# Four transposes of a twelve-layer decoder moved to other banks or other places in their engine's order

## The chip, the cores and the metric

The kernel runs on one core of a Trainium2 chip. The metric is device time in microseconds (us) of one execution, median of several runs. The core has TensorE (the profile's PE for matrix products and PEld for their weight loads), VectorE (DVE), ScalarE (ACT), GpSimd (POOL) and SyncE (SP, which only issues transfers). TensorE writes to PSUM, eight banks of 512 floats in each of 128 partitions; VectorE and ScalarE read it from there. Each engine works its own queue in order, and semaphores tie the queues together.

## What is computed

The reference is a pre-norm decoder of depth 4: 16 sequences of 128 tokens with 128 features, and in each layer a self-attention, a cross-attention and a feed-forward part, each added to the residual `x`. Three kinds of part matter here:

- The cross-attentions of layers 1 and 3 (16 heads of 8 features): `softmax(q k^T / sqrt(8)) v`, with biases on q, k, v and the output, no mask.
- The self-attention of layer 1 (16 heads of 64 features): a windowed causal softmax in each head, then the heads' attention weights are mixed with a 16x16 matrix before they meet the values.
- The feed-forward part of layer 3: product-key retrieval. For each of 8 heads the 8 best of 32 x-keys and of 32 y-keys are found, their 64 sums are ranked, the best 8 name experts out of 1024, and each chosen expert contributes `gelu(x . key_in) * softmax weight * key_out`.

```python
s, i = jax.lax.top_k(sim, k)
all_scores = (sx[..., :, None] + sy[..., None, :]).reshape(b, n, h, k * k)
scores, pk = jax.lax.top_k(all_scores, k)
o = jax.nn.gelu(o, approximate=False) * jax.nn.softmax(scores, axis=-1)
```

## The kernel before

The whole decoder is one program of stages that follow one another, each with its own tiles, banks and semaphores. `NB` is 16: a block is one sequence. Inside a stage a loop over turns is written out by hand for each engine, and the order of the calls in that loop is the order of that engine's queue.

**Plain cross layers** (`narrow_attention`, called with neither `causal` nor `keyed` for L1x and L3x; the same function serves L0x with `keyed` and L0f with `causal`). The PSUM tiles are S (two banks, scores by query), B (four banks, scores by key), Q (one bank: columns 0 to 255 receive the weighted values and the sums) and G (one bank for projections). TensorE's turn t (L1806) is: first half of the scores of block t (L1714), projections of block t+1 (L1734 to L1736), `turn_peak(t-1)`, `back(t-1)`, second half of the scores (L1714), `phase`, `values(t-2)` (L1793, L1797). The softmax's maxima per query come from VectorE (L1912, split in L1918 and L1921). `turn_peak` (L1718) transposes them with TensorE into the first 128 columns of B's bank 0; ScalarE copies the result to `peakT` (L1891) after the three copies of the projections (L1833, L1840, L1850). `back` (L1738) computes `k^T q` in four matmuls (L1757), one for each group of 32 rows r = 0 to 3, each into its own bank of B, and subtracts the maxima with sixteen more (L1762). Because bank 0 holds the transposed maxima until ScalarE has copied them, the order is r = 1, 2, 3, then a wait for `peak_ready`, then r = 0. In the trace a float matmul is two records. The exponentials (L1862) follow, then the values, then VectorE's reciprocal (L1926) and product (L1928), which read bank Q.

**Mixed heads** (`mixed_attention`, L1a). A block is two steps, n = 2b + j, j = 0 or 1, each for eight heads. The banks are S (2), T (2, transposed weights), R (2), G and Y. TensorE's step n (L1402): `turn(n-2)` (L1338, into T), `scores(n)` (L1349, S), `query(n+2)` (L1365, G), `gathered(n-2)` (L1386, R), `project(n-4)` (L1396, Y), `key(n+2)` (L1372, G) and, in steps with j = 1, `norm(b+2)` (L1378): the normalised block is transposed into bank G. G is shared, so `free` (L1354) makes each user wait until ScalarE has copied what the one before left: `q_ready`, `k_ready`, `zs_ready`. ScalarE copies in the same order: keys (L1445), then the norm (L1453).

**Retrieval** (`expert_retrieval`, L3f). A turn t handles selection for block t and, with b = t - 2, eight pairs of heads' grids p = 0 to 7 for block b. TensorE per pair: `logits(p+1)` (L3403, bank pair A), `grids(p+1)` (L3413, bank pair B), `turn(p)` (L3423, transposes of the gated grid into W). ScalarE takes the exponential of A (L3495), VectorE gates it with B (L3566, `gated`, two buffers). `grids(p+1)` waits until VectorE has read B for pair p, and `turn(p)` waits for `gated` of pair p. Between the pairs stand `project(b-1)` (L3455) at p = 0, `levels(t-1)` (L3445) at p = 2 and `similar(t+1)` (L3432, L3436) at p = 4. VectorE's queue holds, after each `gated`: at p = 0 `weigh(b-1, 1)` (L3543) and two selection steps (L3574, L3576), at p = 1 the addition to `x` (L3582) and L3585, at p = 2 L3589 to L3601, at p = 3 L3604 and L3606, at p = 4 `weigh(b, 0)` (L3543) and L3613, at p = 5 and 6 L3548.

```python
                    if has(nxt[0]):
                        logits(*nxt)
                        grids(*nxt)
                    if has(b):
                        turn(b, p)
                    if p == 0 and has(b - 1):
                        project(b - 1)
```

## Time and profile before

| what | value |
|---|---|
| median of 3 runs (lowest, highest) | 3126.98 us (3120.69, 3127.68) |
| the profiled execution's own time | 3130.36 us |
| its span, first to last instruction | 3128.5 us |
| mean granted TensorE clock, share of full speed | 0.936 |
| busy: PE / PEld / DVE / ACT / POOL | 2713.6 / 1940.2 / 2060.5 / 1197.2 / 1156.1 us |

A windows row gives its stretch and length, then busy time and instruction count of PE, PEld, DVE, ACT and POOL, the granted clock, the DMA share and GB/s. The times of every engine are busy times over the whole span; the stages have different limits, so what a change in one of them is worth is read from that stage's own rows. A timeline row gives start, duration, engine, line, operation, output and inputs with their shapes, how many instructions were merged, and in brackets how long the engine sat idle before and what ended that.

### The profile page before, as it was taken

The page shows a single profiled execution, that of the slowest core. Times are in us where ns is not written, and L with a number is a line of the kernel's source. Part 1 is how long each engine was busy: PE and PEld are TensorE (multiplying, and loading weights), DVE is VectorE, ACT ScalarE, POOL GpSimd, SP SyncE. Part 2 cuts the span into 40 slices and gives each one's busy share as a digit, 9 for nine tenths or more (in the row PEclk, how much of TensorE's full clock was granted, in tenths as well). Part 3 has the DMA queues.
Part 4 walks back from the last instruction along what each step waited for, and adds up shares of the span by engine and source line. Part 5 has one row for each costly group of instructions (what it writes and reads, how often), then busy time and mean ns, then how long its engine had stood idle before and what let it go on. Part 6 is the DMA issues. An engine that isn't in the chain of part 4 may idle for free. (4 is left out here: it accounts for less than half of the span.)

```text
span 3128.5 us, 60986 instructions
## 1 busy us (share of the span) xinstructions
PE 2713.6 (87%) x22428; PEld 1940.2 (62%) x22444; DVE 2060.5 (66%) x5008; ACT 1197.2 (38%) x2402; POOL 1156.1 (37%) x1401
## 2 busy tenths in 40 slices
PE   7589597989998979999999798798897597888888
PEld 6467365547776746666787576534797375455555
DVE  3288564237774656565677696398867555599995
ACT  3233132415553432221566365201600133566664
POOL 1186652104443400000455454176502533345552
PEclk9899698989999989999999799799998688899999
DMA  1100000000002033333100100020096000000000
GB/s 62 40 2 2 29 2 2 0 5 1 1 1 85 2 77 99 97 100 95 40 2 2 66 8 4 14 49 0 15 263 159 37 2 2 1 1 1 1 2 14
DMA packets 47906, 108.49 MB, mean 35 GB/s; under 512 B 5632, under 2 KB 10256, under 8 KB 46096
## 3 DMA queue, kind: packets, MB, share of 16 engines
q1 hardware_dynamic: 47632, 104.80, 11.5%
q8 instruction: 176, 2.88, 0.4%
q14 instruction: 98, 0.80, 0.1%
HBM read 99.00 MB, written 5.78 MB: 33 GB/s over the span
## 5 line engine op out<-in xcount | busy, mean ns | idle before, releaser
L3377 POOL TENSOR_TENSOR L3f_spots<-L3f_spots,L3f_value 128x256 bf16<-128x256 bf16 x256 | 168.6, 693 | 169.1 <-DVE L3f_spots L3548 169.1
L3495 ACT ACTIVATE L3f_expd<-L3f_A,L3f_offset 128x512 f32<-128x512 f32 x256 | 162.2, 684 | 91.1 <-PE L3f_A L3403 89.1
L3566 DVE SCALAR_TENSOR_TENSOR L3f_gated<-L3f_B,L3f_expd 128x1024 f32<-128x1024 f32 x128 | 156.5, 1223 | 45.7 <-ACT L3f_expd L3495 38.8
L2435 DVE TENSOR_TENSOR L1f_h<-L1f_gate,L1f_up_ps 128x512 f32<-128x512 f32 x132 | 90.8, 688 | 134.6 <-ACT L1f_gate L2340 115.5
L2308 PEld LDWEIGHTS L1f_y<-weights,L1f_h 128*128 128x128 f32 x1056 | 137.9, 193 | 63.0 <-issue 56.3
L2340 ACT ACTIVATE L1f_gate<-L1f_gate_ps 128x512 f32<-128x512 f32 x132 | 78.9, 598 | 242.0 <-PE L1f_gate_ps L2294 241.8
L3423 PE MATMUL L3f_W<-ident,L3f_gated 128*128 128x128 f32 x1024 | 141.9, 282 | 0.9 <-DVE L3f_gated L3566 0.9
L2308 PE MATMUL L1f_y<-weights,L1f_h 128*128 128x128 f32 x1056 | 138.7, 276 | 4.1 <-DVE L1f_h L2446 4.1
L2294 PE MATMUL L1f_gate_ps<-zT,weights 128*128 128x512 f32 x264 | 137.1, 602 | 0.0
L2296 PE MATMUL L1f_up_ps<-zT,weights 128*128 128x512 f32 x264 | 136.4, 599 | 0.0
L2935 PE MATMUL L2f_values_up<-weights,L2f_values_src 128*128 128x512 f32 x256 | 126.2, 619 | 9.4 <-DVE L2f_values_weighed L2950 9.4
L3026 PE MATMUL L2f_out_y<-weights,L2f_out_h 128*128 128x128 f32 x1024 | 125.4, 285 | 7.1 <-DVE L2f_out_h L3012 6.9
L3423 PEld LDWEIGHTS L3f_W<-ident,L3f_gated 128*128 128x128 f32 x1024 | 111.4, 142 | 31.3 <-issue 30.2
L3026 PEld LDWEIGHTS L2f_out_y<-weights,L2f_out_h 128*128 128x128 f32 x1024 | 122.5, 193 | 10.0 <-DVE L2f_out_h L3012 8.4
L3012 DVE TENSOR_TENSOR L2f_out_h<-weights,L2f_out_share 128x512 f32<-128x512 f32 x128 | 88.4, 692 | 44.7 <-DMA L2f_out_share<-head_shares 36.8
L3403 PE MATMUL L3f_A<-L3f_pickb,L3f_thirds 64*128 64x512 bf16 x768 | 106.6, 384 | 5.1 <-ACT L3f_expd L3495 5.0
L1557 POOL TENSOR_TENSOR L1a_pr<-L1a_pr,L1a_rz 128x512 f32<-128x512 f32 x64 | 66.5, 1040 | 93.8 <-DVE L1a_rz L1520 93.4
L2935 PEld LDWEIGHTS L2f_values_up<-weights,L2f_values_src 128*128 128x128 f32 x256 | 43.8, 190 | 91.1 <-DVE L2f_values_weighed L2950 75.7
L1688 POOL TENSOR_TENSOR L0f_root<-L0f_ms,mhalf 128x32 f32<-128x32 f32 x16 | 86.9, 5433 | 29.7 <-DVE L0f_ms L1952 29.7
L1253 POOL TENSOR_TENSOR L2a_pr<-L2a_pr,L2a_rz 128x512 f32<-128x512 f32 x64 | 65.2, 1039 | 78.6 <-DVE L2a_rz L1213 78.6
L2446 DVE TENSOR_TENSOR L1f_h<-L1f_h,L1f_share 128x512 f32<-128x512 f32 x128 | 87.3, 685 | 10.2 <-DMA L1f_share<-shares 10.2
L1253 POOL TENSOR_TENSOR L2x_pr<-L2x_pr,L2x_rz 128x512 f32<-128x512 f32 x64 | 65.2, 1040 | 71.1 <-DVE L2x_rz L1213 71.1
(667 smaller groups left out, 7265.7 us busy)
## 6 DMA issues: line engine op xcount, KB each, us to landing
L1f_share<-shares SPq DMA_DIRECT2D x128, 256.0 KB, 3.5
L2f_out_share<-head_shares SPq DMA_DIRECT2D x128, 256.0 KB, 7.0
weights<-in_w_L_ffn SPq DMA_DIRECT2D x1, 6432.0 KB, 18.0
weights<-in_w_L_ffn SPq DMA_DIRECT2D x1, 4644.0 KB, 14.4
head_shares<-L2f_values_turnedw SPq DMA_DIRECT2D x16, 256.0 KB, 5.1
weights<-in_w_L_ffn SPq DMA_DIRECT2D x1, 2837.0 KB, 10.4
weights<-in_w_L_attn SPq DMA_DIRECT2D x1, 2180.5 KB, 7.9
weights<-in_w_L_attn SPq DMA_DIRECT2D x1, 2112.0 KB, 8.1
```

The source lines that it names most:

```text
L1253: nc.gpsimd.tensor_tensor(pr[:, u % RING, :, :], pr[:, u % RING, :, :], rz[:, u % 4, :].unsqueeze(2).to_broadcast([P, 4, P]), ALU.mult).th ...
L2294: nc.tensor.matmul(Gp[n % 2][:, :], w["gate"][:, cols], src, start=True, stop=True).then_inc(gate_full, 1)
L2296: nc.tensor.matmul(Up[n % 2][:, :], w["up"][:, cols], src, start=True, stop=True).then_inc(up_full, 1)
L2308: last = nc.tensor.matmul(Y[g % 2][:, part(j)], h[:, (n - LAG) % RING, part(j)], w["down"][:, part(c)], start=(c == 0 and j == 0), stop=(c ...
L2435: v.tensor_tensor(h[:, n % RING, :], gate[:, n % SRING, :], Up[n % 2][:, :], ALU.mult).then_inc(product_ready, 1)
L2935: nc.tensor.matmul(banks[r % ring][:, 0:cols], src[:, br, :], w[:, h * cols:(h + 1) * cols], start=True, stop=True).then_inc(full, 1)
L3026: last = nc.tensor.matmul(Y[grp % 2][:, part(j)], h[:, n % RING, part(j)], w["down"][:, part(c)], start=(c == 0 and j == 0), stop=(c == CH ...
L3377: nc.gpsimd.tensor_tensor(spots[:, g, :, :], spots[:, g, :, :], value[:, g, :].unsqueeze(1).to_broadcast([P, nk, K]), ALU.mult).then_inc(s ...
L3403: last = nc.tensor.matmul(A[:, i, :], thirds[rows, b % 4, third, p % 4, :], pickb[rows, half(p)], start=(third == 0), stop=(third == 2))
L3423: last = nc.tensor.matmul(W[p // 4][:, part(c)], gated[:, p % 2, i, part(c)], consts["ident"][:, :], start=(p % 4 == 0 and i == 0 and c == ...
L3495: nc.scalar.activation(expd[:, p % 2, i, :], A[:, i, :], ACT.Exp, bias=offset[:, b % 2, h:h + 1]).then_inc(exp_ready, 1)
L3566: v.scalar_tensor_tensor(gated[:, p % 2, :, :], B[:, :, :], K + 0.5, expd[:, p % 2, :, :], ALU.is_gt, ALU.mult).then_inc(gated_ready, 1)
```

## The change

In the plain cross layers (`beside` is false) the maxima are transposed into columns 256 to 383 of bank Q; `back` issues all four row groups in order and waits for `peak_ready` after them; the transpose waits for `on_ready`, `values` for `peak_ready`. In the mixed heads the norm is transposed into T's bank 0, ahead of `key`, ScalarE copies it ahead of the keys, G's users no longer wait for `zs_ready`, and `turn` waits for it. In the retrieval `turn` of pair p - 1 stands between `logits(p+1)` and `grids(p+1)`, `project` moves from p = 0 to p = 2, and on VectorE `weigh(.., 1)` from p = 0 to p = 1, the addition to `x` from p = 1 to p = 3, `weigh(.., 0)` from p = 4 to p = 5.

```diff
 mixed_attention, TensorE
                     wait(pe, prT_ready, u - 1)
+                    if k == 0:
+                        wait(pe, zs_ready, bounded((n + 2) // J + 2, NB))
...
-            def free(qs, ks, ns):
+            def free(qs, ks):
                 wait(pe, q_ready, bounded(qs, END))
                 wait(pe, k_ready, bounded(ks, END))
-                wait(pe, zs_ready, bounded(ns, NB))
...
             def norm(b, n):
-                free(n + 1, n + 1, b)
+                wait(pe, prT_ready, 2 * (n - 2) + 1)
                 pe.wait_ge(normal_ready, b + 1)
-                nc.tensor.transpose(G[:, 0:P], normal[:, b % KEPT, :], consts["ident"][:, :]).then_inc(norm_full, 1)
+                nc.tensor.transpose(T[0][:, 0:P], normal[:, b % KEPT, :], consts["ident"][:, :]).then_inc(norm_full, 1)
...
+                if j == J - 1 and seq(b + 2):
+                    norm(b + 2, n)
                 if inside(n + J):
                     key(n + J)
-                if j == J - 1 and seq(b + 2):
-                    norm(b + 2, n + J)
 mixed_attention, ScalarE
+                if j == J - 1 and seq(b + 2):
+                    take_norm(b + 2)
                 if inside(n + J):
                     take_projected(n + J, k_full, kT, k_ready)
-                if j == J - 1 and seq(b + 2):
-                    take_norm(b + 2)
 narrow_attention
+    beside = causal or keyed is not None
+        turned_peak = B[:, 0, 0:P] if beside else Q[:, 2 * P:3 * P]
...
             def turn_peak(b):
                 pe.wait_ge(split_ready, 2 * b + 2)
-                wait(pe, exp_ready, b * SIDE)
-                nc.tensor.transpose(B[:, 0, part(0)], peak[...],
+                if beside:
+                    wait(pe, exp_ready, b * SIDE)
+                else:
+                    wait(pe, on_ready, b - 1)
+                    if b == 0 and folded:
+                        pe.wait_ge(shift_ready, 1)
+                nc.tensor.transpose(turned_peak, peak[...],
...
             def back(b):
-                order = list(range(1, SIDE)) + [0]
+                order = list(range(1, SIDE)) + [0] if beside else range(SIDE)
+                if not beside:
+                    wait(pe, exp_ready, b * SIDE)
...
                 for r in order:
-                    if r == 0:
-                        pe.wait_ge(peak_ready, b + 1)
                     nc.tensor.matmul(B[:, r, :], kT[rows(r), b % 3, :],
...
+                pe.wait_ge(peak_ready, b + 1)
                 for j in range(SIDE):
...
             def values(b):
...
-                if b == 0 and folded:
+                if beside and b == 0 and folded:
                     pe.wait_ge(shift_ready, 1)
+                if not beside:
+                    wait(pe, peak_ready, min(b + 2, NB))
 expert_retrieval, TensorE
                         logits(*nxt)
+                    gone = (b, p - 1) if p else (b - 1, PAIR - 1)
+                    if has(gone[0]):
+                        turn(*gone)
+                    if has(nxt[0]):
                         grids(*nxt)
-                    if has(b):
-                        turn(b, p)
-                    if p == 0 and has(b - 1):
+                    if p == 2 and has(b - 1):
                         project(b - 1)
 expert_retrieval, VectorE (calls of weigh and the addition to x)
                     if p == 0:
-                        if has(b - 1):
-                            weigh(b - 1, 1)
...
                     if p == 1:
                         if has(b - 1):
-                            dve.wait_ge(y_full, b)
-                            v.tensor_tensor(x[:, b - 1, :], x[:, b - 1, :], X[:, 0:P], ALU.add).then_inc(added, 1)
+                            weigh(b - 1, 1)
...
+                    if p == 3 and has(b - 1):
+                        dve.wait_ge(y_full, b)
+                        v.tensor_tensor(x[:, b - 1, :], x[:, b - 1, :], X[:, 0:P], ALU.add).then_inc(added, 1)
...
                     if p == 4:
-                        if has(b):
-                            weigh(b, 0)
...
+                    if p == 5 and has(b):
+                        weigh(b, 0)
```

## Rows read from the trace of the kernel before

**Rows 1.** Windows of four stretches: mixed heads, first plain cross layer, retrieval, one retrieval turn.

```profile
699.00:959.00 260.00, 244.28 (x1881) 196.81 (x1881) 188.03 (x419) 137.25 (x263) 113.55 (x125) 0.99 0.01 1
985.00:1110.00 125.00, 122.33 (x2007) 92.21 (x2011) 73.44 (x141) 51.54 (x150) 48.79 (x71) 1.00 0.02 9
2700.00:3125.00 425.00, 374.48 (x2975) 235.56 (x2974) 362.02 (x1382) 256.90 (x403) 191.60 (x269) 0.99 0.00 1
2867.40:2892.82 25.42, 22.82 (x186) 14.53 (x186) 23.60 (x94) 15.95 (x26) 12.88 (x19) 1.00 0.01 2
```

**Rows 2.** Timeline of one turn of the first plain cross layer.

```profile
1041.09 0.29 DVE L1928 TENSOR_TENSOR L1x_onT<-L1x_Q,L1x_rz 128x128 f32<-128x128 f32 x1
...
1041.71 0.14 PEld L1721 LDWEIGHTS L1x_B<-ident,L1x_peak 128*128 128x128 f32 x1
...
1042.03 0.30 PEld L1757 LDWEIGHTS L1x_B<-L1x_qT,L1x_kT 32*128 32x128 f32 x6 [0.17 <-issue]
...
1042.69 0.29 ACT L1891 CAST L1x_peakT<-L1x_B 128x128 fp32r<-128x128 f32 x1
...
1043.03 0.18 PEld L1757 LDWEIGHTS L1x_B<-L1x_qT,L1x_kT 32*128 32x128 f32 x1 [0.69 <-ACT L1x_peakT L1891]
...
1043.56 0.59 PE L1757 MATMUL L1x_B<-L1x_qT,L1x_kT 32*128 32x512 f32 x1
...
1044.47 0.97 PEld L1714 LDWEIGHTS L1x_S<-L1x_kT,L1x_qT 64*128 64x128 f32 x16
```

**Rows 3.** The same timeline, the layer's last turn that turns maxima.

```profile
1102.56 0.14 PEld L1721 LDWEIGHTS L1x_B<-ident,L1x_peak 128*128 128x128 f32 x1 [0.20 <-DVE L1x_peak L1921]
...
1103.69 0.29 DVE L1928 TENSOR_TENSOR L1x_onT<-L1x_Q,L1x_rz 128x128 f32<-128x128 f32 x1
```

**Rows 4.** Timeline of the mixed heads, end of a step with j = 1.

```profile
822.57 0.97 PEld L1372 LDWEIGHTS L1a_G<-L1a_zs,weights 128*128 128x128 f32 x8
...
823.78 0.59 ACT L1445 COPY L1a_kT<-L1a_G 128x512 f32<-128x512 f32 x1 [2.04 <-PE L1a_G L1372]
...
824.43 0.14 PEld L1378 LDWEIGHTS L1a_G<-ident,L1a_normal 128*128 128x128 f32 x1 [0.88 <-issue]
...
824.80 0.27 ACT L1453 COPY L1a_zs<-L1a_G 128x128 f32<-128x128 f32 x1 [0.44 <-PE L1a_G L1378]
```

**Rows 5.** Timeline of the retrieval, pairs 0 to 4 of one block.

```profile
2871.10 1.23 DVE L3566 SCALAR_TENSOR_TENSOR L3f_gated<-L3f_B,L3f_expd 128x1024 f32<-128x1024 f32 x1 [1.16 <-ACT L3f_expd L3495]
...
2873.53 1.86 PEld L3455 LDWEIGHTS L3f_X<-weights,L3f_hw 128*128 128x128 f32 x16
...
2875.51 0.33 PEld L3403 LDWEIGHTS L3f_A<-L3f_pickb,L3f_thirds 64*128 64x128 bf16 x6
...
2877.92 1.23 DVE L3566 SCALAR_TENSOR_TENSOR L3f_gated<-L3f_B,L3f_expd 128x1024 f32<-128x1024 f32 x1
...
2880.34 2.06 PEld L3445 LDWEIGHTS L3f_Y<-identb,L3f_spots 128*128 128x128 bf16 x32
...
2882.27 1.23 DVE L3566 SCALAR_TENSOR_TENSOR L3f_gated<-L3f_B,L3f_expd 128x1024 f32<-128x1024 f32 x1
...
2882.47 0.33 PEld L3403 LDWEIGHTS L3f_A<-L3f_pickb,L3f_thirds 64*128 64x128 bf16 x6
...
2883.34 1.27 ACT L3495 ACTIVATE L3f_expd<-L3f_A,L3f_offset 128x512 f32<-128x512 f32 x2 [0.17 <-PE L3f_A L3403]
...
2884.70 1.23 DVE L3566 SCALAR_TENSOR_TENSOR L3f_gated<-L3f_B,L3f_expd 128x1024 f32<-128x1024 f32 x1 [0.38 <-ACT L3f_expd L3495]
```

**Rows 6.** The same timeline, last block, where VectorE has no selection work left.

```profile
3113.03 1.23 DVE L3566 SCALAR_TENSOR_TENSOR L3f_gated<-L3f_B,L3f_expd 128x1024 f32<-128x1024 f32 x1 [0.45 <-issue]
...
3114.63 0.86 PEld L3423 LDWEIGHTS L3f_W<-ident,L3f_gated 128*128 128x128 f32 x8 [0.23 <-issue]
...
3117.87 1.23 DVE L3566 SCALAR_TENSOR_TENSOR L3f_gated<-L3f_B,L3f_expd 128x1024 f32<-128x1024 f32 x1 [1.05 <-ACT L3f_expd L3495]
```

**Rows 7.** Timeline at the start of the mixed heads, at the lower granted clock.

```profile
687.68 1.78 PEld L1365 LDWEIGHTS L1a_G<-L1a_zs,weights 128*128 128x128 f32 x8 [0.71 <-ACT L1a_zs L1453]
```

More of the change, by code:

```diff
@@ L1362, in query @@
                 pe.wait_ge(zs_ready, b + 1)
-                free(n, n, b + 1)
+                free(n, n)
                 for c in range(4):
@@ L1369, in key @@
                 b, j = divmod(n, J)
-                free(n + 1, n, b + 1)
+                free(n + 1, n)
                 for c in range(4):
@@ L1452, in take_norm @@
                 wait(act, half_done, J * (b - KEPT + 1))
-                nc.scalar.copy(zs[:, b % KEPT, :], G[:, 0:P]).then_inc(zs_ready, 1)
+                nc.scalar.copy(zs[:, b % KEPT, :], T[0][:, 0:P]).then_inc(zs_ready, 1)
             for n in steps:
@@ L1719, in turn_peak @@
                 pe.wait_ge(split_ready, 2 * b + 2)
-                wait(pe, exp_ready, b * SIDE)
-                nc.tensor.transpose(B[:, 0, part(0)], peak[:, b % 2, :, :].rearrange("p r c -> p (r c)"),
+                if beside:
[4 more added lines that the diff above has]
+                        pe.wait_ge(shift_ready, 1)
+                nc.tensor.transpose(turned_peak, peak[:, b % 2, :, :].rearrange("p r c -> p (r c)"),
                                     consts["ident"][:, :]).then_inc(peak_full, 1)
@@ L1890, in _ @@
                     wait(act, st_full, b - 1)
-                    nc.scalar.copy(peakT[:, b % 2, :], B[:, 0, part(0)]).then_inc(peak_ready, 1)
+                    nc.scalar.copy(peakT[:, b % 2, :], turned_peak).then_inc(peak_ready, 1)
                     exponential(b)
```

## The prediction

> **What bounds the kernel now.** The change touches four stages, so I read the windows of those stages first, then a timeline of one turn of each, looking for the engine without gaps. In the mixed heads and in the plain cross layers that is TensorE: busy 244.28 of 260 us and 122.33 of 125 us, nothing else above three quarters [rows 1]. What TensorE waits for there goes straight into the time. In the retrieval it is VectorE: in one turn of 25.42 us it is busy for 23.60 and TensorE for 22.82 [rows 1], and the only idle stretches of VectorE that I find in a turn are 1.16 us before pair 0 and 0.38 us before pair 4, both ended by ScalarE's exponential [rows 5]. The rest is its own handshakes. All three stretches are at the full granted clock, 0.99 to 1.00 [rows 1].
>
> **Plain cross layers.** In a turn the three loads of r = 1, 2, 3 start at 1042.03. The transposed maxima are copied from 1042.69 to 1042.98. Only then, at 1043.03 after 0.69 us of idle, does r = 0 start; its second pass starts at 1043.56, and 0.91 us after that, corrections done, the next scores load at 1044.47 [rows 2]. First load to next scores: 2.44 us. After the change r = 0 starts beside the others. A pass takes 0.53 us (1043.56 - 1043.03), so the four second passes start 0.53 us after the first load and the scores could load 0.91 us later, at 1.44: 1.00 us less, or 0.98 with the few hundredths that a fourth load needs. That is the most. The corrections also need the copied maxima, which come no earlier than now, at 1.00 us; if their weight loads (0.18 us) and their drain all begin only then, the scores load at about 1.71, which is 0.73 us less. Nearest to what the row shows is the middle, since the row groups are freed at 1.06 us and the copy comes at nearly the same time: I take 0.87 us. Blocks 0 to 13 make 14 such turns, 12.2 us.
>
> The new wait of the transpose is for VectorE's product of the block before (`on_ready`). That product ends at 1041.38 and the transpose loads at 1041.71 [rows 2], both counted from the same turn start, so 0.33 us of slack remains, and behind the wait stand all of `back` and the second scores. The slack is gone where scores or projections are missing: in the turn of block 15 the transpose loads at 1102.56 and the product ends at 1103.98 [rows 3], a new wait of 1.42 us against 0.4 us gained (there the copy comes early already, so only part of the pass was exposed). Block 14's turn comes out even. Per layer 12.2 - 1.0 = 11.2 us; the two layers 22.4 us, with ends 2 x 9.2 = 18.4 and 2 x 12.7 = 25.4 (14 x 0.73 or 0.98, less 1.0). `values` waits for a copy made earlier in the same turn: nothing. What becomes late next in such a turn: VectorE, 73.44 busy of 125 us, and GpSimd, 48.79 [rows 1], are far from a turn shortened by a tenth.
>
> **Mixed heads.** In the step with j = 1 the key matmuls load from 822.57 to 823.54; the norm, which shares bank G with them, waits until ScalarE has copied the keys (823.78 plus 0.59 us) and loads at 824.43, 0.88 us of idle [rows 4]. Loads overlap (eight, each 0.19 us long, fit in 0.97 us, one every 0.11), so the place lost is 0.88 + 0.19 - 0.11 = 0.96 us. The norm's own load and matmul are moved, not added: 0.11 us of queue in either place, now ahead of `key` and behind `project`, and it reads nothing that is made late. `norm` is called with `key` for blocks 1 to 15: 15 x 0.96 = 14.4 us. The new wait is that of `turn` for the copied norm: norm load to end of ScalarE's copy takes 0.64 us (824.43 to 825.07) [rows 4], while the eight key matmuls between norm and `turn` cover 0.89 us or more; 0.25 us of slack. ScalarE takes the norm in idle it has now (2.04 us before the keys' copy [rows 4]), so the key copy behind it isn't late. What would be late next is the scores' wait for that key copy; in steps with j = 0 the order key, turn, scores runs without a gap today, and j = 1 becomes like them. Least: 15 x (0.88 - 0.11) = 11.5 us; most 14.8.
>
> **Retrieval.** VectorE's work is the same in sum, so only its idle counts. *Before pair 0* the exponential will be ready earlier, because the logits no longer stand behind a `turn` of 1.02 us; what remains is the loop through bank pair B: in the timeline the grids load 0.05 us after the gating ends and run 0.39 us, about 0.5 us with the handshake. 1.16 becomes 0.5: 0.66 us gained. *Before pair 4* it goes the other way. Today `project` runs at p = 0 (1.98 us from its load to the next logits), in the shadow of VectorE's selection work [rows 5]. Moved to p = 2 it stands in one row with `levels` (2.13 us to the next logits), and both must wait for grids(3), so for the end of `gated` of pair 2, at 2879.15 [rows 5]. From there: grids load after 0.05, 0.33 to the load behind them (as from grids to `turn` now), `project` 1.80 without its switch back, `levels` 2.13, logits load at 4.31, exponential 0.87 later (2882.47 to 2883.34) for 1.27, pair 4 can be gated at about 6.5 us. Today it is gated 5.55 us after that end (2884.70) [rows 5]. VectorE meanwhile gains 0.28 us of work there (the addition to `x`, taken from p = 1), so it idles for 1.0 us instead of 0.38. Turn: +0.95 at pair 4, -0.28 at p = 1 where the addition left, -0.5 to -0.66 before pair 0: +0.15 us, 14 full turns, +2.1 us. *The last two blocks* have no selection work. There two pairs take 4.84 us (3113.03 to 3117.87) [rows 6], because VectorE, TensorE's turn and ScalarE alternate. With `turn` in the shadow of the exponential the loop is logits to exponential 0.87, exponential 1.27, handshake 0.05, so 2.19 us instead of 2.42: 14 pairs at 0.23 us, -3.2 us. Sum -1.1 us; I take 1.0 gained. The moves of `weigh` change which pair its 0.68 us stand behind, and what waits for them (`turn` of pairs 1 and 5, `project`) stands a pair or more later: nothing.
>
> Each switch between row groups costs TensorE idle: 0.17 us before a 64-row load and 0.23 us before a 128-row load [rows 2, 6]. Per pair there are two switches before the change and two after it, but `project` with `levels`, and `similar`, used to follow a `turn` of the same shape and now follow grids: two more pairs of switches in a turn, 0.80 us. They are in my path at p = 2 and covered by VectorE at p = 4. With all of them on the path the retrieval would lose 16 x 0.80 = 12.8 us, which is rival B; in my sum only those at p = 2 count. The Trainium skill ("TensorEngine Tiling (Array Packing)", Key Properties) states that changing the tiling mode, not just the tile, drains the TensorE; the trace agrees (0.17 and 0.23 us), and a reader who goes by this rule alone would come to B.
>
> **The sum.** 22.4 + 14.4 + 1.0 = 37.8 us. The profiled execution took 3130.4 us around a span of 3128.5, 3.4 us above the median 3127.0. Its time would be 3092.6; against the median, 3089.2, which I give as 3089.
>
> **The rivals.**
> *A, the fourth group doesn't run beside the three*, or the corrections wait anyway: then r = 0 follows the three as today, and the layers give no more than 0.17 us of drain in each of 28 turns, 5 us. For it: no row shows four float matmuls at once. Against: three start together, and the corrections in the same rows go by fours. Time 3127 - 14.4 - 5 - 1 = 3107. Chance 0.09.
> *B, the retrieval pays every switch*, its TensorE path setting the pace from p = 2 on: 12.8 us lost less the 3.2 gained at the end, so 9.6 us worse instead of 1.0 better: 3089 + 10.6 = 3100. For it: TensorE is only 2.6 us short of the turn [rows 1]. Chance 0.13.
> *C, the retrieval gains its idle*: if the exponential of pair 4 is not late, 0.38 + 0.66 us in 14 turns, and 3.2 at the end, 17.8 us: 3127 - 36.8 - 17.8 = 3072. Against it is the path above. Chance 0.07.
> *D, slower: the granted clock falls in the retrieval.* Pairs 0 and 1 lose `project` as filling, and TensorE idles longer behind VectorE there. At the lower level (1.2 GHz) eight loads take 1.78 us [rows 7] against 0.97 at 2.4 GHz [rows 4]; a turn's 22.82 us of TensorE then make about 41, 15.6 us more. Two such turns leave 3120, three give 3136, which is where it turns slower, and four of the 16 give 3089 + 62 = 3151. Against: the idle stretches today are nearly as long and the clock stays 1.00 [rows 1]. Chance 0.02.
> *E, the waits only change their names*: the copy of the maxima and the copy of the keys are followed by other waits of the same length, within 0.3% of 3127. Chance 0.02.
>
> **How the numbers follow.** The forecast has 0.67. Its own ends are 18.4 + 11.5 - 2 and 25.4 + 14.8 + 6, so 3081 to 3099. To hold 8 in 10 the range takes in B and most of the way to A and C: 3077 to 3104. About 0.3% is what a measurement of this kernel can tell from no change, 9.4 us: all of forecast, A, B and C are faster by more, 0.96; E gives the 0.02 for no difference, D the 0.02 for slower.
>
> **What would show it.** Right: transposes of maxima 7.1 to 7.2 us apart where the timeline has 8.01 now, with r = 0 starting within hundredths of r = 1 to 3; norms of the mixed heads some 31 us apart for two blocks where it has 32.89 now, and no idle before L1378; in the retrieval turns of 25.4 to 25.7 us, an idle of about 1 us before pair 4's gating and 0.5 before pair 0's, pairs 2.2 us apart in the last block. Wrong: a gap before the corrections (L1762) longer than 0.2 us, a wait of the first `turn` for the norm's copy, a turn of the retrieval above 26 us or below 25, or a granted clock below 0.95 in these stages.

## The result and the profile after

| | before | after |
|---|---|---|
| median, 20 runs each (lowest to highest) | 3124.95 us (3117.59 to 3131.16) | 3117.62 us (3110.87 to 3126.42) |
| after divided by before, 95% interval | | 0.9974 (0.9966 to 0.9983) |
| span of the profiled execution, mean granted clock | 3128.5 us, 0.936 | 3109.3 us, 0.932 |

The change makes the kernel faster, but by 7 us, not by the 36 to 38 that were forecast: 3117.6 lies outside the range, which ended at 3104. The table that finds the place is the length of each stage, from the first to the last instruction that names one of its tiles in the trace:

| stage | before | after | difference | forecast |
|---|---|---|---|---|
| L1a, mixed heads | 321.4 us | 306.2 us | -15.2 | -14.4 |
| L1x, plain cross layer | 142.2 | 131.9 | -10.3 | -11.2 |
| L3x, plain cross layer | 146.7 | 132.1 | -14.6 | -11.2 |
| L3f, retrieval | 479.4 | 503.3 | +23.9 | -1.0 |

The other ten stages differ by 2.6 us at most. (The opening of L3x before, up to the second copy of the maxima, takes 4.4 us more than that of L1x; without this the layer gained 10.2, like L1x. A long opening of L3x stands in single executions of the changed layer too, as in the one of project_at_1, so it is not the change's.) Three stages of four did what the prediction said, and the fourth gave some three fifths of their gain back.

**Plain cross layers.** A turn of L1x after the change, timeline:

```profile
1041.19 0.14 PEld L1729 LDWEIGHTS L1x_Q<-ident,L1x_peak 128*128 128x128 f32 x1
...
1041.50 0.31 PEld L1765 LDWEIGHTS L1x_B<-L1x_qT,L1x_kT 32*128 32x128 f32 x8 [0.17 <-issue]
...
1042.16 0.29 ACT L1902 CAST L1x_peakT<-L1x_Q 128x128 fp32r<-128x128 f32 x1
...
1042.50 0.53 PEld L1771 LDWEIGHTS L1x_B<-L1x_peakT,L1x_minus 32*128 32x128 f32 x16 [0.69 <-ACT L1x_peakT L1902]
...
1043.10 0.97 PEld L1717 LDWEIGHTS L1x_S<-L1x_kT,L1x_qT 64*128 64x128 f32 x16
```

Set this beside [rows 2]: the loads of the scores by key are now one row of eight where six and two were, and the scores load 1.60 us after the first of them, against 2.44. That is 0.84 us gained where 0.87 was forecast. The idle of 0.69 us before the corrections (L1771) is in weight loads; TensorE's array is busy with the eight products then (1.14 us from 1041.50). ScalarE's copies of the maxima are 7.16 to 7.17 us apart in eleven turns in a row, 8.01 before. The new wait stands in the layer's last turn:

```profile
1076.20 0.30 PE L1729 MATMUL L1x_Q<-ident,L1x_peak 128*128 128x128 f32 x1 [1.50 <-DVE L1x_onT L1939]
1076.44 1.14 PE L1765 MATMUL L1x_B<-L1x_qT,L1x_kT 32*128 32x512 f32 x8
```

1.50 us for VectorE's product; 1.42 was forecast, and that turn takes 6.66 us instead of 5.52.

**Mixed heads.** The same place as [rows 4]:

```profile
812.62 0.14 PEld L1379 LDWEIGHTS L1a_T<-ident,L1a_normal 128*128 128x128 f32 x1
...
812.73 0.97 PEld L1373 LDWEIGHTS L1a_G<-L1a_zs,weights 128*128 128x128 f32 x8
...
813.04 0.27 ACT L1454 COPY L1a_zs<-L1a_T 128x128 f32<-128x128 f32 x1 [1.26 <-PE L1a_T L1379]
...
813.62 0.91 PEld L1340 LDWEIGHTS L1a_T<-ident,L1a_pr 128*128 128x128 f32 x8
```

The norm loads without idle, its copy ends at 813.31, and the transposes that wait for it load at 813.62. The 0.88 us are gone. Blocks are 15.51 us apart, 16.44 before: 0.93 us, where 0.96 was forecast.

**Retrieval.** Windows of one turn each (columns as in [rows 1]); the last two run from one gating of pair 0 to the next and are neighbours in one execution:

```profile
2841.00:2868.40 27.40, 24.65 (x187) 15.61 (x187) 22.87 (x94) 15.81 (x26) 12.86 (x19) 0.94 0.00 1
2947.55:2974.96 27.41, 24.66 (x186) 15.55 (x186) 22.88 (x93) 15.83 (x25) 12.88 (x19) 0.94 0.01 2
2974.96:3000.87 25.91, 23.16 (x186) 14.77 (x186) 22.79 (x93) 15.83 (x25) 12.88 (x19) 1.00 0.00 1
```

The turn of before took 25.42 us at a clock of 1.00 [rows 1]. Now nearly all take 27.4 to 27.5 at 0.94, and one takes 25.91 at 1.00, with the same number of instructions and the same work of VectorE; only TensorE's busy time differs, by the same 1.50 us as the turn. From one gating to the next, pairs 0 to 7, in us. The second row is the first with the prediction's terms put in: 0.68 for each `weigh` from 0 to 1 and from 4 to 5, 0.28 out of pair 1, 0.95 at pair 3, and what the sum of +0.15 leaves before pair 0, that is in pair 7:

| pair | 0 | 1 | 2 | 3 | 4 | 5 | 6 | 7 |
|---|---|---|---|---|---|---|---|---|
| before | 4.34 | 2.47 | 4.35 | 2.43 | 4.44 | 2.54 | 2.48 | 2.37 |
| by the prediction's terms | 3.66 | 2.87 | 4.35 | 3.38 | 3.76 | 3.22 | 2.48 | 1.85 |
| after | 3.78 | 2.87 | 3.52 | 6.05 | 3.84 | 3.13 | 2.48 | 1.79 |

Six of eight are as forecast within 0.12 us. Pairs 2 and 3 together are 9.57 instead of 7.73: nearly the whole miss. Their timeline:

```profile
2839.94 1.28 ACT L3513 ACT_TABLE_LOAD   x1
...
2840.82 0.86 PEld L3434 LDWEIGHTS L3f_W<-ident,L3f_gated 128*128 128x128 f32 x8 [0.42 <-issue]
2841.24 0.21 ACT L3513 ACTIVATE L3f_logz<-L3f_total 128x8 f32<-128x8 f32 x1
2841.46 1.28 ACT L3508 ACT_TABLE_LOAD   x1
2841.52 1.22 DVE L3579 SCALAR_TENSOR_TENSOR L3f_gated<-L3f_B,L3f_expd 128x1024 f32<-128x1024 f32 x1
...
2842.76 1.26 ACT L3508 ACTIVATE L3f_expd<-L3f_A,L3f_offset 128x512 f32<-128x512 f32 x2
2842.80 0.10 PEld L3424 LDWEIGHTS L3f_B<-L3f_pickb,L3f_levelT 64*128 64x128 bf16 x2 [1.12 <-DVE L3f_gated L3579]
2842.80 0.39 PE L3424 MATMUL L3f_B<-L3f_pickb,L3f_levelT 64*128 64x512 bf16 x2 [0.89 <-DVE L3f_gated L3579]
...
2844.14 0.36 PEld L3414 LDWEIGHTS L3f_A<-L3f_pickb,L3f_thirds 64*128 64x128 bf16 x6 [1.24 <-issue]
2844.17 1.10 PE L3414 MATMUL L3f_A<-L3f_pickb,L3f_thirds 64*128 64x512 bf16 x6 [0.97 <-ACT L3f_expd L3508]
2844.39 1.22 DVE L3579 SCALAR_TENSOR_TENSOR L3f_gated<-L3f_B,L3f_expd 128x1024 f32<-128x1024 f32 x1
2845.20 1.57 PEld L3434 LDWEIGHTS L3f_W<-ident,L3f_gated 128*128 128x128 f32 x8 [0.70 <-issue]
...
2847.10 0.10 PEld L3424 LDWEIGHTS L3f_B<-L3f_pickb,L3f_levelT 64*128 64x128 bf16 x2 [0.33 <-issue]
...
2847.64 2.02 PEld L3466 LDWEIGHTS L3f_X<-weights,L3f_hw 128*128 128x128 f32 x16 [0.44 <-issue]
...
2849.58 2.06 PEld L3456 LDWEIGHTS L3f_Y<-identb,L3f_spots 128*128 128x128 bf16 x32
...
2851.70 0.33 PEld L3414 LDWEIGHTS L3f_A<-L3f_pickb,L3f_thirds 64*128 64x128 bf16 x6
...
2853.92 1.23 DVE L3579 SCALAR_TENSOR_TENSOR L3f_gated<-L3f_B,L3f_expd 128x1024 f32<-128x1024 f32 x1 [2.92 <-PE L3f_B L3424]
```

Read it from the top. Behind the exponential of pair 1, ScalarE takes the logarithm of the normaliser and loads a table before it and another after it (1.28 + 0.21 + 1.28 us). So the exponential of pair 2 runs late, to 2844.02, and the logits of pair 3, which overwrite what it reads, wait 1.24 us for it. Ahead of them the grids of pair 2 wait 1.12 us for the gating of pair 1. These two figures are idle of the weight loads; the matmuls idle for 0.89 and 0.97 us. `project` used to fill this stretch. Right behind the two idle stretches, eight loads of `turn` take 1.57 us instead of 0.86: the granted clock has fallen. Windows to either side of that point:

```profile
2841.52:2845.20 3.68, 1.82 (x12) 0.51 (x11) 3.64 (x11) 2.49 (x3) 3.68 (x6) 0.92 0.00 0
2845.20:2848.20 3.00, 3.00 (x15) 2.23 (x14) 2.93 (x21) 1.78 (x3) 1.31 (x2) 0.53 0.00 0
```

TensorE's matmuls are busy for half of the first one; in the second they are busy all the time, and the clock is 0.53, so almost wholly at the lower of its levels (1.2 of 2.4 GHz). The first stretch begins with the gating of pair 1. The 3.68 us behind the same gating in the kernel before, where `project` ends just after it and the logits follow without idle:

```profile
2875.44:2879.12 3.68, 3.07 (x24) 1.38 (x22) 3.64 (x12) 3.02 (x5) 2.95 (x5) 1.00 0.00 0
```

3.07 us busy there, 1.82 now. The slow stretch falls exactly on the path to pair 4: grids(3) load 1.49 us after the gating of pair 2 ended (2845.61), where I had 0.05, then `project`, `levels`, the logits, `turn` and the grids of pair 4 follow, and VectorE idles 2.92 us before pair 4. Its row names the grids and not the exponential as what ended the wait; the exponential was done 0.04 us before them.

### The profile page after: what moved, and what is told of

It is laid out like the page before. It is cut to its first block and busy times, and to the rows that moved or that the text cites. A ratio compares the mean times of both kernels' runs of the same rounds, so it can differ in the third digit from the quotient of the medians.

```text
span 3109.3 us, 60983 instructions
## 1 busy us (share of the span) xinstructions
PE 2704.3 (87%) x22444; PEld 1938.9 (62%) x22444; DVE 2047.3 (66%) x5008; ACT 1194.6 (38%) x2402; POOL 1156.0 (37%) x1401
## 5 line engine op out<-in xcount | busy, mean ns | idle before, releaser
L3434 PEld LDWEIGHTS L3f_W<-ident,L3f_gated 128*128 128x128 f32 x1024 | 118.2, 148 | 56.7 <-issue 56.1
L3434 PE MATMUL L3f_W<-ident,L3f_gated 128*128 128x128 f32 x1024 | 150.8, 294 | 0.3 <-DVE L3f_gated L3579 0.3
L3414 PE MATMUL L3f_A<-L3f_pickb,L3f_thirds 64*128 64x512 bf16 x768 | 109.2, 388 | 31.9 <-ACT L3f_expd L3508 25.4
L3037 PEld LDWEIGHTS L2f_out_y<-weights,L2f_out_h 128*128 128x128 f32 x1024 | 120.5, 193 | 10.3 <-DVE L2f_out_h L3023 8.0
## 6 DMA issues: line engine op xcount, KB each, us to landing
weights<-in_w_L_ffn SPq DMA_DIRECT2D x1, 4644.0 KB, 14.4
```

What stands on the lines that cost most here:

```text
L3037: last = nc.tensor.matmul(Y[grp % 2][:, part(j)], h[:, n % RING, part(j)], w["down"][:, part(c)], start=(c == 0 and j == 0), stop=(c == CH ...
L3414: last = nc.tensor.matmul(A[:, i, :], thirds[rows, b % 4, third, p % 4, :], pickb[rows, half(p)], start=(third == 0), stop=(third == 2))
L3434: last = nc.tensor.matmul(W[p // 4][:, part(c)], gated[:, p % 2, i, part(c)], consts["ident"][:, :], start=(p % 4 == 0 and i == 0 and c == ...
```

## The experiments

Every kernel here is the changed kernel with the edit shown, and every one computes the reference's whole result. Ratios are to the kernel before. "Turn" is the usual distance of the gatings of pair 0 in the profiled execution, "clock" the mean granted clock over twelve such turns.

| run | median us | ratio (95% interval) | L3f us | turn us | clock |
|---|---|---|---|---|---|
| after | 3117.6 | 0.9974 (0.9966, 0.9983) | 503.3 | 27.46 | 0.943 |
| retrieval_undone | 3092.5 | 0.9896 (0.9870, 0.9922) | 481.1 | 25.42 | 1.00 |
| retrieval_undone_again | 3091.3 | 0.9900 (0.9883, 0.9917) | 481.2 | 25.4 | 1.00 |
| fill_idle | 3103.8 | 0.9932 (0.9905, 0.9958) | 490.1 | 26.25 | 1.00 |
| fill_first_gap | 3103.6, one run | | 486.8 | 25.91 | 1.00 |
| project_at_1 | 3089.5 | 0.9874 (0.9842, 0.9906) | 472.8 | 25.27 | 1.00 |
| project_at_1_again | 3084.8 | 0.9878 (0.9857, 0.9898) | 475.7 | 25.27 | 1.00 |
| project_alone | 3120.3 | 0.9979 (0.9963, 0.9995) | 510.1 | 27.2 | 0.984 |
| log_at_0 | 3114.2 | 0.9961 (0.9946, 0.9976) | 500.2 | 27.27 | 0.937 |
| log_at_0_project_at_1 | 3116.0 | 0.9971 (0.9958, 0.9984) | 503.6 | 27.4 | 0.943 |
| levels_at_3 | 3088.1 | 0.9887 (0.9870, 0.9905) | 474.5 | 25.18 | 1.00 |
| first_group_last | 3142.7, one run | | 499.9 | | |
| norm_behind_key | 3130.6, one run | | 503.4 | | |

**retrieval_undone: is the loss all in the retrieval?** `expert_retrieval` as before the change, the attention parts as after it.

```diff
                         logits(*nxt)
-                    gone = (b, p - 1) if p else (b - 1, PAIR - 1)
-                    if has(gone[0]):
-                        turn(*gone)
-                    if has(nxt[0]):
                         grids(*nxt)
-                    if p == 2 and has(b - 1):
+                    if has(b):
+                        turn(b, p)
+                    if p == 0 and has(b - 1):
                         project(b - 1)
 (and the three moves on VectorE undone)
```

> The retrieval as before, the plain cross layers and the mixed heads as changed. If the three stages simply add up, the time is the 3125 us of before less what the spans of the three attention stages lost in the traces (15.2 + 10.3 + 14.6 = 40 us): 3085 us, ratio to before 0.987, and the retrieval's turn is 25.4 us again. If the shorter attention stages disturb the retrieval in some way (its clock, its start), its turn stays above 26 us and the time above 3100.

Yes, although the time was to be 3085 us by the traces and is 3092.5. L3f is 481.1 us against 479.4, its turns 25.42 at clock 1.00. The attention parts alone are worth 1.04% (0.8 to 1.3), 32 us; 36.8 was forecast for them and lies inside the interval. The repeat, with more rounds, gives 1.00% (0.83 to 1.17), 31 us; its upper end, 36.6, is 0.2 short of the forecast.

> The retrieval as before beside the changed attention stages again, ratio to before about 0.989. If both come out alike, what the turned pair brings in the traces is below what the runs can tell.

**fill_idle: path or clock?** Ten transposes of a constant, into a part of bank X that nobody reads, in each of the two idle stretches of pair 1. They add work to TensorE and remove none.

```diff
+            def idle_work(n, t, b):
+                wait(pe, sims_ready, min(t + 1, NB))
+                wait(pe, added, b - 1)
+                for i in range(n):
+                    nc.tensor.transpose(X[:, 3 * P:4 * P], consts["ident"][:, :], consts["ident"][:, :])
...
                         turn(*gone)
+                    if p == 1 and has(b):
+                        idle_work(10, t, b)
                     if has(nxt[0]):
                         grids(*nxt)
+                    if p == 1 and has(b):
+                        idle_work(10, t, b)
```

> The changed kernel, with ten extra transposes of the identity in each of the two places at pair 1 of the retrieval where TensorE idles for some 1.1 us; their result is read by nobody. Clock theory (the idle at pair 1 lets the granted clock fall, and the work behind it runs at 1.2 GHz): clock 1.00 in the retrieval, turn 27.46 us down to 25.6 to 26.0, time about 3117 - 25 = 3092 us, although TensorE does more. Path theory (project and levels in one row behind pair 2 are too long at any clock): turn 27.5 us or more, 3118 us or more.

The kernel does more and is 14 us faster than the changed one (13 by the ratios, whose intervals don't overlap). That is less than was expected, 3092 us and turns of 25.6 to 26.0: the turn is 26.25, as the second filling stands on the path (the next run leaves it out). One turn, and its timeline at pair 1:

```profile
2808.47:2834.70 26.23, 25.34 (x206) 16.87 (x206) 22.80 (x94) 15.85 (x25) 12.88 (x19) 1.00 0.00 1
```

```profile
2812.37 1.12 PEld L3474 LDWEIGHTS L3f_X<-ident 128*128 128x128 f32 x10
...
2813.98 1.07 PEld L3474 LDWEIGHTS L3f_X<-ident 128*128 128x128 f32 x10 [0.23 <-issue]
...
2815.98 0.85 PEld L3434 LDWEIGHTS L3f_W<-ident,L3f_gated 128*128 128x128 f32 x8 [0.42 <-issue]
```

The eight loads behind the filling take 0.85 us, the full clock; pair 3 is down from 6.05 to 4.82 us. So the larger part of the loss is the clock, and it falls because of the idle at pair 1. The Trainium skill ("TensorE: Matmul & The Clock Gate", A second HAM failure mode: psum-queue depth-cycling) tells of a kernel in which short idles between groups of matmuls make the clock gate go back and forth between its two levels; this trace agrees, with 1.12 and 1.24 us of idle of the weight loads and some 1.5 us lost per turn.

**fill_first_gap** keeps only the first of the two calls.

> The changed kernel with ten extra transposes only in the first of the two idle places of pair 1, ahead of the grids of pair 2. Clock theory: what counts is how much TensorE idles around pair 1, so half the filling may be enough; if so clock 1.00 and turn near 26.2 us as with both filled, if not 27.4 us and 0.94. Path theory: 27.4 us or more.

Half the filling does as much for the clock, though 1.10 us of idle remain ahead of the logits, and costs less: the turn is 25.91 us, exactly the odd turn of the changed kernel, which the clock had spared. Pairs 0 to 2 keep their lengths to 0.01 us, so the filling moved nothing else. That separates the two terms: 27.46 - 25.91 = 1.55 us per turn is clock, 25.91 - 25.42 = 0.49 us is path. At full clock pairs 2 and 3 take 3.51 + 4.51 = 8.02 us where 7.73 was forecast; grids(3) load 0.32 us after the gating of pair 2, behind the late logits(3) and `turn`, not 0.05, and pair 4 is gated 6.80 us after it:

```profile
2824.01 0.10 PEld L3424 LDWEIGHTS L3f_B<-L3f_pickb,L3f_levelT 64*128 64x128 bf16 x2 [0.17 <-issue]
...
2830.49 1.23 DVE L3587 SCALAR_TENSOR_TENSOR L3f_gated<-L3f_B,L3f_expd 128x1024 f32<-128x1024 f32 x1 [2.26 <-PE L3f_B L3424]
```

**project_at_1: one place earlier.** `project` at p = 1, where the idle is, instead of p = 2.

```diff
-                    if p == 2 and has(b - 1):
+                    if p == 1 and has(b - 1):
                         project(b - 1)
```

> The changed kernel with project at p = 1 instead of p = 2, the rest as changed. Clock theory: half of the idle of pair 1 is filled, the clock stays near 1.00 and the turn is 24.6 to 25.3 us; time 3075 to 3085 us. Path theory: project no longer stands in front of levels, so the turn is also below 25.5 us, but the clock row stays at 0.95 and the work at pairs 1 and 2 still runs at the lower level.

```profile
2815.96 1.27 ACT L3508 ACTIVATE L3f_expd<-L3f_A,L3f_offset 128x512 f32<-128x512 f32 x2
2816.00 0.10 PEld L3424 LDWEIGHTS L3f_B<-L3f_pickb,L3f_levelT 64*128 64x128 bf16 x2 [1.12 <-DVE L3f_gated L3579]
2816.59 1.86 PEld L3466 LDWEIGHTS L3f_X<-weights,L3f_hw 128*128 128x128 f32 x16 [0.50 <-DVE L3f_hw L3556]
```

The first idle stays, the second is filled with real work, the clock stays at 1.00, and `levels` stands alone before pair 4: 3.86 us for pair 3. The turn is 25.27, L3f 472.8, 30 us below the changed kernel's and 7 below the one before. This beats both kernels: 1.26% under the kernel before, and the repeat over more rounds gives 1.22% (1.02 to 1.43). The time of 3089.5 us lies above the 3075 to 3085 that were expected.

> Project at p = 1 again, in more rounds and beside the retrieval as before: its turn is 25.27 us against 25.42, and its last two blocks are shorter by about 5 us, so it should be 7 to 8 us faster than the retrieval as before, ratio to before about 0.987.

Beside retrieval_undone_again on the same chip it is 6.5 us faster, where 7 to 8 were expected, and the runs of the two don't overlap (3083.9 to 3086.6 and 3088.2 to 3097.4 us); the intervals of their ratios do, so how much the moved `turn` brings at the full clock is not settled to the microsecond.

**project_alone: is it the move of `project` or of `turn`?** The retrieval as before, except that `project` stands at p = 2 and the addition to `x` at p = 3.

```diff
-                    gone = (b, p - 1) if p else (b - 1, PAIR - 1)
-                    if has(gone[0]):
-                        turn(*gone)
-                    if has(nxt[0]):
                         grids(*nxt)
+                    if has(b):
+                        turn(b, p)
                     if p == 2 and has(b - 1):
                         project(b - 1)
 (and VectorE's two moves of weigh undone)
```

> The retrieval as before, except that project stands at p = 2 and the addition to x at p = 3 (turn and weigh stay where they were). Path theory: at the full clock gated of pair 4 comes 1.0 to 1.9 us later, turn about 26.4 us. Clock theory: pairs 0 and 1 lose 1.98 us of TensorE work, the clock falls there too (0.95), and the turn is 27 us or more. If neither, the turn stays at 25.4 and it is the moved turn of the pair that costs.

It loses more than the whole change does: L3f 510.1 us, nine turns of 27.2 to 27.5 at clock 1.00, four of 28.2 to 28.3 at 0.94, so it fits neither expectation exactly. Pair 3 takes 4.2 us where it took 2.43. So the move of `project` alone does damage, most of it here as path (1.8 us a turn) and little as clock. The fall in nearly every turn needs the moved `turn` as well, or is at least not there without it; `turn` moved with `project` left at p = 0 was not run. A row of this kernel is also a warning against a simple rule of gaps, from a turn whose mean clock is 1.00:

```profile
2823.26 0.10 PEld L3424 LDWEIGHTS L3f_B<-L3f_pickb,L3f_levelT 64*128 64x128 bf16 x2 [2.66 <-DVE L3f_gated L3577]
```

This one idle (2.17 us in the matmuls) is longer than either of the two in the changed kernel, and the clock stayed up.

**log_at_0 and log_at_0_project_at_1: ScalarE out of the way?** The logarithm with its two table loads goes behind the exponential of pair 0, with `project` at 2 and at 1.

```diff
-                    if p == 1 and has(t - 1):
+                    if p == 0 and has(t - 1):
                         act.wait_ge(total_ready, t)
                         wait(act, offset_ready, t - 1)
                         nc.scalar.activation(logz[:, :], total[:, :], ACT.Ln).then_inc(logz_ready, 1)
```

> The changed kernel, with the logarithm of ScalarE (two table loads of 1.28 us each around it) behind the exponential of pair 0 instead of pair 1. It is the start of the chain as I read it: table loads at pair 1 hold the second exponential, that holds the logits of pair 3, TensorE idles 1.24 us and works at 1.2 GHz behind it. If so, the logits of pair 3 no longer wait, the turn falls from 27.46 to 25.6 us if the clock then stays at 1.00, and to about 26.5 us if the remaining idle (now in front of the grids of pair 3) still lets it fall; time 3090 to 3105 us. If the tables don't matter, 27.4 us and 3118.

> Both moves: logarithm at pair 0 and project at p = 1. If VectorE's order now sets the pace apart from one wait before pair 4, the turn is 24.8 to 25.0 us (25.27 with project at p = 1 alone), about 3080 us. If the wait before pair 4 is TensorE's levels and not the late exponential, it stays within 0.1 us of 25.27 and the time is that of project at p = 1 alone.

Both miss. The 2.77 us move the wait with them: now the exponential of pair 1 is late, and TensorE has one idle stretch instead of two. From the second kernel:

```profile
2819.41 0.36 PEld L3414 LDWEIGHTS L3f_A<-L3f_pickb,L3f_thirds 64*128 64x128 bf16 x6 [2.20 <-issue]
2819.44 0.82 PE L3414 MATMUL L3f_A<-L3f_pickb,L3f_thirds 64*128 64x512 bf16 x6 [1.93 <-ACT L3f_expd L3508]
...
2820.19 1.42 PEld L3434 LDWEIGHTS L3f_W<-ident,L3f_gated 128*128 128x128 f32 x8 [0.42 <-issue]
```

The clock falls right behind it (1.42 us for eight loads; 0.94 over the turn), and with `project` next in line at the lower clock even the better place doesn't help: 2.47 us for its loads instead of 1.86. The logarithm with its table loads makes an idle stretch in either place; what the kernel would do without that stretch no run shows.

**levels_at_3: the rest of the wait before pair 4.** `project` at 1, `levels` one pair later, its copy on ScalarE at p = 4.

```diff
-                    if p == 2 and has(b - 1):
+                    if p == 1 and has(b - 1):
                         project(b - 1)
-                    if p == 2 and has(t - 1):
+                    if p == 3 and has(t - 1):
                         levels(t - 1)
...
-                    if p == 3 and has(t - 1):
+                    if p == 4 and has(t - 1):
                         n = t - 1
                         act.wait_ge(level_full, n + 1)
```

> Project at p = 1 and levels at p = 3 (its copy by ScalarE at pair 4). VectorE waits 1.5 us for the grids of pair 4 when levels stands in front of them. Moved behind them, that wait goes and a smaller one (up to 1.0 us) comes at pair 6: turn 24.6 to 25.0 us if the clock stays at 1.00; about 3080 us. If the emptier pair 2 lets the clock fall (0.94 to 0.95), the turn is 26 us or more.

Pair 3 falls from 3.86 to 2.16 us and pair 5 rises from 3.13 to 4.31: the wait moves two pairs on. The turn is 25.18 where 25.27 was and 24.6 to 25.0 had been expected, and the time is that of project_at_1 within the intervals. In the profiled execution the first turn took 29.88 us at clock 0.77, where project_at_1's took 25.98 at 0.88, which hides the gain in L3f's span; the cause of that is open.

**first_group_last: is it the bank or the order that gains in the cross layers?** The maxima stay in bank Q, but r = 0 goes last and waits for them again.

```diff
-                order = list(range(1, SIDE)) + [0] if beside else range(SIDE)
+                order = list(range(1, SIDE)) + [0]
...
                 for r in order:
+                    if r == 0:
+                        pe.wait_ge(peak_ready, b + 1)
```

> The changed kernel, but in the plain cross layers r = 0 stands last again and waits for the copied maxima, although they now lie in bank Q. If the gain comes from r = 0 running beside the other three, it is gone: turn 8.0 us, the first layer's span back from 131.9 to about 143 us. If it comes from the bank alone (the transpose no longer behind the exponentials), the span stays at 132 us.

```profile
1046.20 0.31 PEld L1767 LDWEIGHTS L1x_B<-L1x_qT,L1x_kT 32*128 32x128 f32 x6 [0.17 <-issue]
...
1046.86 0.29 ACT L1904 CAST L1x_peakT<-L1x_Q 128x128 fp32r<-128x128 f32 x1
1047.20 0.18 PEld L1767 LDWEIGHTS L1x_B<-L1x_qT,L1x_kT 32*128 32x128 f32 x1 [0.69 <-ACT L1x_peakT L1904]
```

The turns are 8.01 us again, as before the change, and the last two 7.09 and 7.06 instead of 6.64 and 5.52. So the four groups side by side bring all of the gain, and the other bank alone only costs: 2.0 us a layer in the last two turns. L1x takes 146.2 us, L3x 144.0, against 142.2 for L1x before; another 2 us of L1x's span lie outside these turns, mostly behind the last copy, and are not there in L3x.

**norm_behind_key: bank or place in the mixed heads?** The norm stays in T's bank, but behind `key` on TensorE and behind its copy on ScalarE.

```diff
-                if j == J - 1 and seq(b + 2):
-                    norm(b + 2, n)
                 if inside(n + J):
                     key(n + J)
+                if j == J - 1 and seq(b + 2):
+                    norm(b + 2, n)
 (ScalarE's take_norm moved in the same way)
```

> The changed kernel, but in the mixed heads the norm is transposed behind the key matmuls again (into bank T) and copied behind the keys. If the place in the queue is what counts, the idle only moves: the transposed weights of the next step now wait for the copied norm, some 1.1 us in 15 steps, and the span goes from 306.2 back to about 321 us. If freeing bank G is enough, it stays at 306 to 308 us.

```profile
772.61 0.14 PEld L1379 LDWEIGHTS L1a_T<-ident,L1a_normal 128*128 128x128 f32 x1
...
772.92 0.59 ACT L1446 COPY L1a_kT<-L1a_G 128x512 f32<-128x512 f32 x1 [2.04 <-PE L1a_G L1373]
773.41 0.27 ACT L1454 COPY L1a_zs<-L1a_T 128x128 f32<-128x128 f32 x1
...
773.79 0.85 PEld L1340 LDWEIGHTS L1a_T<-ident,L1a_pr 128*128 128x128 f32 x8 [1.03 <-issue]
```

The norm itself no longer idles, yet L1a takes 320.4 us, nearly all of the 321.4 from before. The wait has changed its place: ScalarE copies the norm behind the keys, and `turn` idles 1.03 us for that copy. The bank pays only together with the place ahead of `key`, on both engines.

## Why the prediction was wrong

**Right, with their sizes.** The fourth group runs beside the three (0.85 us a turn, 0.87 forecast; rival A is out). The new wait at the end of the cross layers is 1.50 us for 1.42. The mixed heads give 0.93 us a block for 0.96. In the retrieval pairs 0, 1 and 4 to 7 came out as worked out within 0.12 us, VectorE's busy time in a turn fell by less than 1 us, and the pair of mode switches per pair of heads didn't set the pace: at full clock the turn is 25.9 us and with `project` at 1 it is 25.27, so rival B, all switches paid, is out. Its 3100 would have been nearer to the result, but for a reason that isn't there. (The 0.17 and 0.23 us that I priced as idle of TensorE are idle of its weight loads, and the 0.17 of rows 2 stands before a 32-row load. The matmuls follow without a gap: in the kernel before, the grids run from 2872.38 for 0.39 us and those of `turn` start at 2872.70.) Rival C did not occur either: pair 4 is late.

**The step that failed** is "Before pair 4". It took grids(3) at 0.05 us after the gating of pair 2 and everything behind it at full clock, and the turn at +0.15 us. The turn is 2.0 us longer, grids(3) load at 1.49 us, and the path to pair 4 is 8.31 us instead of 6.5. Two things are in that difference.

The larger is the clock. I had it as rival D, with the right reason ("pairs 0 and 1 lose `project` as filling") and the wrong size and chance. I priced it as whole turns at 1.2 GHz, 15.6 us each (16.5 if the 1.78 and 0.97 us are carried through), in which two to four turns would have had to fall, gave it 0.02, and set against it that the idles of before were nearly as long and that the clock stays at 1.00. What happens is smaller and nearly constant: 3.4 us at the lower level and 1.55 us lost each time, in 12 of the 14 full turns and in block 14's, some 19 us (from the first gating to the last 424.3 us, and 404.9 in fill_first_gap). The idles of before were nearly as long only in the weight loads, 0.62 and 0.88 us; in the matmuls they were 0.13 and 0.39, against 0.89 and 0.97 now, and they had `project` between them; the change took it out and left the two stretches with 0.10 us of loads between them. And even the kernel before had one such slow stretch that I didn't see: its turn of block 13 took 26.52 us at clock 0.94. A rival that costs 1.5 us in each of 14 turns and one that costs 15 in some are two rivals, and I wrote only the second. fill_idle and fill_first_gap show that the clock is the cause and that filling the idle removes it.

The smaller is path, 0.5 us a turn against the 0.15 forecast, and it starts at ScalarE: I had not followed its queue through pair 1. The logarithm and its table loads delay the exponential of pair 2, that delays logits(3), and these stand ahead of `turn` and grids(3). So at full clock grids(3) load 0.27 us later than I had them, the path to pair 4 is 6.80 us for 6.5, and the rest is mostly 0.12 us at pair 0. Pair 2 itself became 0.83 us shorter, which I had not foreseen (below), but that bought nothing: VectorE only waits longer before pair 4, 2.26 us at full clock where I had 1.0.

**The last two blocks** were to gain 3.2 us and lost 0.9. Block 14's turn grew from 23.27 to 25.11; in fill_first_gap it is 23.58, so 1.5 of that is clock and 0.3 path: what `turn` gives in the other pairs, `project` and `levels` in one row take back, with no selection work over them (pair 3: 6.78 us, 6.06 at full clock). In block 15 the pairs are 2.27 us apart, where 2.19 was forecast from ScalarE's loop; the rows name the grids as what ended VectorE's wait, and the matmuls of a pair (0.82, 1.09 and 0.39 us) fill the 2.27, so there TensorE sets the pace. Before, the pairs alternated between 2.27 and 2.57, and the block gained 0.9 us.

Summed over the retrieval, from the first gating to the last: the first 14 turn distances together +22.9 us, block 14 +1.8, block 15 -0.9, so +23.8, which is the stage's +23.9. Of the forecast gain of 37.8, the attention parts' 36.8 are nearly there (31 to 32 by the timed runs, 40 by the one pair of traces, of which 4.4 are the odd opening of L3x), and the retrieval's 1.0 is 24 the other way. Between the timed medians of the changed kernel and retrieval_undone lie 25 us.

What stays open: why 1.12 and 1.24 us of idle bring the clock down in 12 of 14 full turns (10 and 12 in first_group_last and norm_behind_key, which have the same retrieval), while project_alone's 2.66 us leave it up in most. The filling experiments show that the filling restores it, not what the chip weighs.

## What to carry to other kernels

Before moving a piece of TensorE's work out of a stretch where another engine sets the pace, list what is left of TensorE there: filling that costs nothing on the path may be what keeps the granted clock up, and the price of losing it here was a slow stretch in nearly every turn, on whatever stood next in the queue. Put a moved piece where the trace shows idle (p = 1 here: 0.9878 of the time before) and not in one row with the next longest piece. And follow the queue of each engine through the stretch, table loads of ScalarE included, since a bank or a place is only worth what the next wait leaves of it (norm_behind_key, first_group_last, log_at_0).

## What the hardware showed that I had not expected

The clock can go either way on the same code: neighbouring turns of one execution with equal instructions took 27.41 us at 0.94 and 25.91 us at 1.00.

A small operation of VectorE took five times as long beside one of GpSimd. Pair 2 shortened from 4.35 to 3.52 us although its work is the same, because a subtraction of 128x64 elements no longer coincides with GpSimd's addition over 128x512. Before the change, and after it:

```profile
2878.87 1.16 POOL L3367 TENSOR_TENSOR L3f_thirds<-L3f_rest,L3f_thirds 128x512 bf16<-128x512 f32 x1 [0.73 <-ACT L3f_thirds L3504]
2879.06 1.05 DVE L3589 TENSOR_TENSOR L3f_gless<-L3f_gbest 128x64 f32<-128x64 f32 x1
```

```profile
2845.54 0.21 DVE L3599 TENSOR_TENSOR L3f_gless<-L3f_gbest 128x64 f32<-128x64 f32 x1
...
2846.08 1.16 POOL L3378 TENSOR_TENSOR L3f_thirds<-L3f_rest,L3f_thirds 128x512 bf16<-128x512 f32 x1 [0.73 <-ACT L3f_thirds L3517]
```

In the first it starts 0.19 us after GpSimd's operation and ends 0.08 us after that one's end; in the second it is over before GpSimd starts. It is so in the whole trace: before the change twelve of the sixteen subtractions take 1.04 to 1.05 us, all of them beside the addition; after it none coincides and fifteen take 0.21 to 0.22. The Trainium skill ("GPSIMD Engine Reference", Specifications) says that GpSimd's interfaces to SBUF are shared with VectorE, with contention for VectorE's instructions that have two inputs in SBUF, as this subtraction has; the rows agree, 1.05 against 0.21 us. No run here isolates it.
